# Staging gathered matrix pieces of four units in memory, with the first layer's sums moved to the end of the loop

**Profiler page.** How to read it: one execution, slowest core, us unless ns; L and a number is a source line. 1 busy time by engine, 2 the same in 40 slices (tenths; PEclk the granted TensorE clock), 3 DMA queues, 4 the chain that set the end, 5 groups by cost and what they waited for, 6 DMA issues and landing times.

```text
span 522.6 us, 14080 instructions
## 1 busy us (share of the span) xinstructions
PE 417.7 (80%) x5494; PEld 288.3 (55%) x5494; DVE 352.0 (67%) x838; ACT 153.9 (29%) x259; POOL 275.6 (53%) x337
## 2 busy tenths in 40 slices
PE   0884777878788999998899998998989924994991
PEld 0783767778785444444444444544444413893991
DVE  1553888879866266775786766768668766658746
ACT  4695878677343211011110111101111000111113
POOL 0555774767470557777677776777776250000000
PEclk9998555555555999999999998999999965897896
DMA  7979998885470898888978897887989000000001
GB/s 277 267 260 286 328 318 298 290 284 196 179 267 21 295 347 305 308 324 326 351 268 294 310 367 298 309 315 278 342 302 357 26 20 5 4 4 1 4 4 40
DMA packets 34486, 118.60 MB, mean 227 GB/s; under 512 B 13008, under 2 KB 19280, under 8 KB 21456
## 3 DMA queue, kind: packets, MB, share of 16 engines
q1 hardware_dynamic: 21120, 56.04, 32.4%
q0 software_dynamic: 13312, 61.75, 31.7%
HBM read 110.56 MB, written 18.87 MB: 248 GB/s over the span
## 4 chain that ended last, share of the span: by engine, by line
DMA 24%; PE 23%; DVE 19%; issue 15%; POOL 9%; ACT 6%; SPq 2%; DVEq 1%; POOLq 1%; ACTq 0%
DMA listed_f<-adjT,picks 7%; PE bank L1129 7%; PE bank L1131 7%; PE bank L1130 7%; DMA slots<-adj 5%; DMA gathered<-xw,gather_idx 5%; DMA row<-adj 4%; POOL slots L494 4%; DVE slots L729 4%; POOL gathered L508 3%; ACT slots L565 3%; POOL listed_f L485 2%; DMA r_pairs<-slots 2%; PE bank L1328 1%; DVE row L927 1%
## 5 line engine op out<-in xcount | busy, mean ns | idle before, releaser
L1129 PE MATMUL bank<-slots,listed 128*128 128x512 f16 x256 | 97.0, 379 | 0.0
L1130 PE MATMUL bank<-slots,listed 128*128 128x512 f16 x256 | 97.0, 379 | 0.0
L1131 PE MATMUL bank<-slots,listed 128*128 128x512 f16 x256 | 97.0, 379 | 0.0
L1187 PE MATMUL bank<-ident,slots 128*128 128x128 f16 x512 | 59.6, 310 | 41.5 <-ACT slots L565 40.5
L494 POOL DMA_INDIRECT slots<-r_pairs,picks x64 | 66.0, 1031 | 42.2 <-PE bank L1131 21.7
L1187 PEld LDWEIGHTS bank<-ident,slots 128*128 128x128 f16 x512 | 51.8, 145 | 45.1 <-ACT slots L565 29.8
L485 POOL DMA_INDIRECT listed_f<-adjT,picks x64 | 62.2, 972 | 22.3 <-issue 15.5
L508 POOL DMA_INDIRECT gathered<-xw,gather_idx x60 | 57.1, 952 | 26.0 <-issue 14.8
L626 ACT ACTIVATE listed<-listed_f,t_scaled 128x128 f16<-128x128 f32 x64 | 25.2, 400 | 104.1 <-DMA listed_f<-adjT,picks 100.9
L881 DVE SCALAR_TENSOR_TENSOR listed<-listed_f,t_scaled,listed 128x128 f16<-128x128 f32 x64 | 21.4, 350 | 46.1 <-ACT listed L626 42.5
L1129 PE MATMUL bank<-slots,at 128*128 128x64 f16 x512 | 50.1, 198 | 2.6 <-DVE slots L1045 2.6
(11 more groups left out here) (199 smaller groups left out, 984.9 us busy)
## 6 DMA issues: line engine op xcount, KB each, us to landing
r_pairs<-slots SPq DMA_DIRECT2D x16, 1024.0 KB, 9.6
slots<-r_pairs SPq DMA_DIRECT2D x16, 1024.0 KB
slots<-adj SPq DMA_DIRECT2D x10, 1024.0 KB, 8.5
row<-adj SPq DMA_DIRECT2D x6, 1024.0 KB, 7.0
listed_f<-adjT SPq DMA_DIRECT2D x16, 64.0 KB, 9.8
own_pairs<-listed SPq DMA_DIRECT2D x16, 64.0 KB, 9.3
own_l<-own_pairs SPq DMA_DIRECT2D x16, 64.0 KB
listed_f<-adjT,picks POOLq DMA_INDIRECT x64
```

What stands on the lines that cost most here:

```text
L1129: nc.tensor.matmul(acc, lhs_hi, rhs_hi, start=start, stop=False, skip_group_check=skip)
L1130: nc.tensor.matmul(acc, lhs_hi, rhs_lo, start=False, stop=False, skip_group_check=skip)
L1131: return nc.tensor.matmul(acc, lhs_lo, rhs_hi, start=False, stop=stop, skip_group_check=skip)
L1187: ins = nc.tensor.transpose(banks[t][:, :].bitcast(F16)[:, bass.ts(k, P)], nat[u][:, part, bass.ts(h * KB // 2 + k, P)], ident16[:, :])
```

**Timings so far.**

| | before |
|---|---|
| median of 3 runs | 520.39 us |
| profiled execution, its own time | 524.35 us |
| its span | 522.6 us |
| granted TensorE clock, mean | 0.838 |
| TensorE busy | 417.7 us, 80% |
| VectorE busy | 352.0 us, 67% |
| GpSimd busy | 275.6 us, 53% |
| ScalarE busy | 153.9 us, 29% |
| DMA issued by GpSimd | 61.75 MB, 31.7% of 16 engines |
| DMA issued by SyncE | 56.04 MB, 32.4% of 16 engines |

**Task.**

```python
def reference(x, adj, theta, W0, b0, t, W2, b2, W3):
    # layer 0: normalised polynomial of adj, four largest entries of each row
    S = laplacian(adj)                       # A * dinv[:, None] * dinv[None, :]
    S = I + S * sigmoid(theta[0]) + S @ S * sigmoid(theta[1])
    S = laplacian(S)
    S = S * (rank_in_row(S) < 4)
    x = layernorm(x + (S @ x) @ W0.T + b0)
    # layer 1
    x = layernorm(x + 1.0 - 0.1 * x - 0.01 * sum(x * (adj @ x), axis=1))
    # layer 2
    h = (adj @ x + x) / (rowsum(adj) + 1)
    x = layernorm(x + normalise(relu(concat(x, h) @ W2 + b2)))
    # layer 3
    return layernorm(x + (adj @ x) @ W3)
```

**Patch.** Unit 0's pieces are gathered as soon as the lists are there, before the waits for the stored rows. The pieces of units 2 to 5 are gathered ahead of the loop into the buffer `row`, stored from there in memory, and each unit's four pieces are later loaded from there by ScalarE's queue. VectorE, which writes `row`, starts unit 0 after the last of these stores. The feature gathers go between the third and the fourth slot, instead of behind the fourth. `LAG`, the distance in row blocks at which TensorE adds the first layer's sums, becomes 13.

```diff
-    LAG = 2
+    LAG = 13
+    STAGED = range(2, 6)
...
+        staged_f = row[:, :].rearrange("p (s b c) -> p s b c", b=UNIT, c=P)
...
             sp.dma_start(own, r_dram[0:P, :]).then_inc(own_loaded, 16)
+            for s in range(len(STAGED)):
+                sp.wait_ge(staged_gathered[s], 16 * UNIT)
+                sp.dma_start(staged_dram[s * P:s * P + P, :], row[:, s * UNIT * P:(s + 1) * UNIT * P]) \
+                    .then_inc(staged_stored[s], 16)
             with sp.Fori(1, KB) as i:
...
+            def gather_unit(v, h, best_of=None):
+
                 wait_apart(pool, picked, v + 1)
                 for b in range(UNIT):
...
+                    if b == UNIT - 1 and best_of is not None:
+                        gather_best(best_of)
+                    gather_piece(v, b, picks[h])
+                    gather_rows(v, b, picks[h])
+
+            def stage(v):
+
+                s = STAGED.index(v)
+                nc.gpsimd.tensor_copy(staged_picks[:, s], lists[:, bass.ds(slots_of(v), UNIT), :]).then_inc(picked, 1)
+                pool.wait_ge(picked, s + 2 + (v == STAGED[-1]))
+                for b in range(UNIT):
                     pool.indirect_dma_start(
...
+                        out=staged_f[0:SLOT, s, b, :], out_offset=None, in_=adjT,
+                        in_offset=bass.IndirectOffsetOnAxis(ap=staged_picks[:, s, b, 0:1], axis=0),
+                    ).then_inc(staged_gathered[s], 16)
...
             pool.wait_ge(lists_ready, 1)
+            pick(0, 0)
+            pool.wait_ge(picked, 1)
+            for b in range(UNIT):
+                gather_piece(0, b, picks[0])
             pool.wait_ge(slots_zeroed, 1)
             pool.wait_ge(xw_stored, 16)
             for u in range(DEPTH):
                 pool.wait_ge(r_stored[u], 16 * turns[u])
-            for h in range(2):
-                pool.wait_ge(own_stored[h], 16 * KB // 2)
             pool.wait_ge(tp_ready[3], KB)
-            pick(0, 0)
-            gather_unit(0, 0)
+            for b in range(UNIT):
+                gather_rows(0, b, picks[0])
+            more = unit_count(pool)
+            units, total = more + 1, more * KB + KB
+            stage(STAGED[0])
+            stage(STAGED[1])
+            stage(STAGED[2])
             pick(1, 1)
-            gather_unit(1, 1)
+            pool.wait_ge(picked, 5)
+            for b in range(UNIT):
+                gather_piece(1, b, picks[1])
+            stage(STAGED[3])
+            for b in range(UNIT):
+                gather_rows(1, b, picks[1])
             pool.wait_ge(lists_ready, 2)
-            pick(2, 0)
-            with pool.Fori(1, units * (KB // 2)) as pair:
+            for v in STAGED:
+                for b in range(UNIT):
+                    if b == UNIT - 1:
+                        gather_best(v - 2)
+                    gather_rows(v, b, staged_picks[:, STAGED.index(v)])
+            pick(STAGED[-1] + 1, 0)
+            with pool.Fori(STAGED[-1] // 2 + 1, units * (KB // 2)) as pair:
                 for h in range(2):
                     v = pair * 2 + h
-                    gather_unit(v, h)
+                    gather_unit(v, h, best_of=v - 2)
                     pick(v + 1, 1 - h)
-                    gather_best(v - 2)
...
+            def load_staged(v):
+
+                s = STAGED.index(v)
+                act.wait_ge(staged_stored[s], 16)
+                act.wait_ge(listed_ready, v * UNIT)
+                for b in range(UNIT):
+                    act.dma_start(listed_f[:, b, :], staged_dram[s * P:s * P + P, b * P:b * P + P]) \
+                        .then_inc(staged_loaded[b], 16)
+
+            for v in range(STAGED[-1]):
+                unit(v, after_first=v > 0)
+            with act.Fori(STAGED[-1], more * KB + (KB - 1)) as v:
                 unit(v)
...
             dve.wait_ge(g_ready, CH)
+            for s in range(len(STAGED)):
+                dve.wait_ge(staged_stored[s], 16)
             unit(0, after_first=False)
```

More of the change, by code:

```diff
@@ L80, in leave, with graph_layers @@
         self.base, self.n = self.start + turns * self.per, 0
-def graph_layers(nc, xT, x, adj, adjT, tables, theta, w0T, b0, w2, b2, w3, xw_dram, r_dram, own_dram, out):
+def graph_layers(nc, xT, x, adj, adjT, tables, theta, w0T, b0, w2, b2, w3, xw_dram, r_dram, own_dram, staged_dram, out):
     N, F = x.shape
@@ L126, in graph_layers @@
         picks = [sb(f"picks{h}", [SLOT, UNIT, 2], U32) for h in range(2)]
+        staged_picks = sb("staged_picks", [SLOT, len(STAGED), UNIT, 2], U32)
         more_units = sb("more_units", [P, 1], U32)
@@ L261, in graph_layers @@
         picked = sem("picked")
+        staged_gathered = [sem(f"staged_gathered{v}") for v in STAGED]
+        staged_loaded = [sem(f"staged_loaded{b}") for b in range(UNIT)]
+        staged_stored = [sem(f"staged_stored{v}") for v in STAGED]
         ident_ready = sem("ident_ready")
@@ L466, in _, with slots_of, pick @@
                 .then_inc(slots_zeroed, 1)
-            more = unit_count(pool)
-            units, total = more + 1, more * KB + KB
-            def pick(v, h):
+            def slots_of(v):
+                if isinstance(v, int) and v == 0:
+                    return 0
                 i = v // units
                 i = i if isinstance(i, int) else i.with_bounds(min_val=0, max_val=KB)
-                slot0 = i * KB + (v % units) * UNIT
+                return i * KB + (v % units) * UNIT
+            def pick(v, h):
+                slot0 = slots_of(v)
@@ L476, in pick, with gather_piece @@
                 nc.gpsimd.tensor_copy(picks[h][:, :, :], lists[:, bass.ds(slot0, UNIT), :]).then_inc(picked, 1)
-            def gather_unit(v, h):
-                first = isinstance(v, int) and v == 0
+            def gather_piece(v, b, idx):
+                if not (isinstance(v, int) and v == 0):
+                    wait_apart(pool, listed_ready, v * UNIT + (b + 1 - UNIT))
+                pool.indirect_dma_start(
+                    out=listed_f[0:SLOT, b, :], out_offset=None, in_=adjT,
+                    in_offset=bass.IndirectOffsetOnAxis(ap=idx[:, b, 0:1], axis=0),
+                ).then_inc(listed_loaded[b], 16)
@@ new lines, in gather_rows @@
+            def gather_rows(v, b, idx):
+                if not (isinstance(v, int) and v == 0):
+                    if b < UNIT - 1:
+                        wait_apart(pool, slot_used[b], v)
+                    else:
+                        wait_apart(pool, tile_ready, v * CH)
+                pool.indirect_dma_start(
+                    out=slots[0:SLOT, b].rearrange("p u n -> p (u n)"), out_offset=None, in_=r_dram,
+                    in_offset=bass.IndirectOffsetOnAxis(ap=idx[:, b, 1:2], axis=0),
+                    bounds_check=N - 1, oob_is_err=False,
+                ).then_inc(r_loaded[b], 16)
@@ L481, in gather_unit @@
+            def gather_unit(v, h, best_of=None):
                 wait_apart(pool, picked, v + 1)
                 for b in range(UNIT):
-                    if not first:
-                        wait_apart(pool, listed_ready, v * UNIT + (b + 1 - UNIT))
-                    pool.indirect_dma_start(
-                        out=listed_f[0:SLOT, b, :], out_offset=None, in_=adjT,
-                        in_offset=bass.IndirectOffsetOnAxis(ap=picks[h][:, b, 0:1], axis=0),
-                    ).then_inc(listed_loaded[b], 16)
@@ L624, in split_listed @@
                         act.wait_ge(tile_ready, v * CH)
-                act.wait_ge(listed_loaded[b], v * 16 + 16)
+                if isinstance(v, int) and v in STAGED:
+                    act.wait_ge(staged_loaded[b], STAGED.index(v) * 16 + 16)
+                else:
+                    skipped = 0 if isinstance(v, int) else len(STAGED)
+                    act.wait_ge(listed_loaded[b], v * 16 + (16 - skipped * 16))
                 nc.scalar.activation(listed[0:SLOT, b, HI, :], listed_f[0:SLOT, b, :], ACT.Copy,
@@ L632, in unit @@
                     split_listed(v + 1, b)
+                if isinstance(v, int) and v + 2 in STAGED:
+                    load_staged(v + 2)
                 if after_first:
@@ L640, in deviation0 @@
                     .then_inc(sd_ready, 1)
+            for h in range(2):
+                act.wait_ge(own_stored[h], 16 * KB // 2)
             for b in range(UNIT):
@@ L650, in _ @@
                 nc.scalar.mul(g_bc[:, bass.ts(q, CW)], G_BANKS[q][:, :], 1.0 / V_SCALE).then_inc(g_ready, 1)
-            unit(0, after_first=False)
-            with act.Fori(1, more * KB + (KB - 1)) as v:
+            def load_staged(v):
[8 more added lines that the diff above has]
+            with act.Fori(STAGED[-1], more * KB + (KB - 1)) as v:
                 unit(v)
@@ L1390 @@
     r_pairs = nc.dram_tensor("r_pairs", (n, 2 * n), F16, kind="Internal").ap()
+    staged_pieces = nc.dram_tensor("staged_pieces", (4 * P, 4 * P), F32, kind="Internal").ap()
     own_pairs = nc.dram_tensor("own_pairs", (n, 2 * P), F16, kind="Internal").ap()
```

(2 more changed lines are left out.)

**Effect.** The edit cost 8.5% of the run time.

The changed kernel takes 566.11 us (median of 4 runs, 561.57 to 570.82) against 518.88 us for the kernel before on the same chip (515.86 to 522.79): a ratio of 1.0852, 95% interval 1.0789 to 1.0915. It is 47 us slower. Its span is 569.0 us, against 522.6 us before; the two traces differ by 46.4 us, as much as the medians within 1 us.

A forecast was written before the change was run, and what follows sets the result against it. The prediction saw no single owner of the loop from unit 1 to 15: GpSimd's picks come 15.31 us apart, VectorE's scalings 15.9 us. Its terms, -6 - 5 + 7 - 3 - 1 = -8 us, gave 512 us, between 502 and 523.

The forecast's parts named there:

- Units 6 to 15 at 15.4 us a unit: Loop, units keeping twelve gathers: slack and earlier feature gathers hiding part of a landing, 10 x 0.5 = 5 us saved.
- Units 2 to 5 at 14.3 us a unit: Loop, staged units: four of twelve gathers leave GpSimd; products and gathered features set the pace, 4 x 1.6 = 6 us saved.
- The start, 7 us lost to a late scaling of unit 0: Before the loop: VectorE scales unit 0 only after the last staging store, near 188 us instead of 180.70, 7 us lost.
- Thirteen blocks of the first layer's sums moved behind the loop: After the loop: about 18 us of sums at full clock fill TensorE's wait, the clock does not fall, 3 us saved.
- Unit 0's pieces gathered earlier, 1 us saved: At the start: unit 0's pieces land sooner, 1 us saved.
- The strongest way to slower: Start and loop: store lands after 192 us, TensorE idles and loses its clock, loop keeps 15.9 us; 527 us in all.

**Why the prediction was wrong.**

The forecast was a gain of 8 us; the kernel lost 47. The main cause is the order of the gathers: GpSimd issues the four feature gathers ahead of the fourth slot's piece, and this closes a chain through VectorE's fixed order in the loop from unit 6 on, where a unit then takes 19.2 us in the mean and not 15.6. With only the features moved back behind the slot the changed kernel took 538.43 us and not 566.11; with only that move made in the kernel before, that kernel took 588.87 us and not 522.38; and with the fourth piece alone put ahead of the features, the changed kernel took 538.78 us.

- **Units 6 to 15 at 15.4 us a unit, since "the features asked for before the last slot hide part of a landing": this step failed.** It counted what the earlier features give to VectorE and not what the later piece takes from it. The piece now waits for indices that VectorE makes last in a unit, and VectorE splits that piece before its search, though the search doesn't need it. From new indices to the first gather 0.9 us, four feature gathers 5.00 us, landing of the piece 4.35 us in the mean (2.69 to 6.05), split and search 5.4 us, features 3.8 us, and the indices are new again: 19.5 us in a unit, where I had 15.4. The stretch from unit 5 to unit 15 (counted, as all stretches here, between VectorE's scalings of the two units' rows of products) was to save 5 us and lost 35.4. The order that makes the chain is seen in the code before any run: the split of the third and fourth piece is written ahead of the search. The Trainium skill's page "Perfetto Trace Analysis" says in its section on the tensor engine's instructions that ScalarE, VectorE and GpSimd work strictly first in, first out; the trace agrees: the search started 0.26 us after a split that had stood 8.08 us.
- **Units 2 to 5 at 14.3 us a unit, 6 us saved because four of their gathers are staged: half the size, and not by the staging.** From unit 1 to unit 5 a unit took 63.00 / 4 = 15.75 us against 65.82 / 4 = 16.46: 2.8 us saved in all. Their pieces come from memory, not from GpSimd, so the chain doesn't close there. But with the same staging and the features back behind the slot the stretch took 66.5 us, and 66.6 us when row block 1's rows were loaded earlier too, no less than before: VectorE's wait for the split pieces fell from 11.1 us to 3.3 and 2.9, and its wait for the gathered features rose from 3.2 us to 9.4 and 9.7. What saved time here is the earlier features, 61.5 to 63.0 us with them; that the direction came out was luck.
- **The start, 7 us lost to a late scaling of unit 0: about the right size in two traces of three, and partly for another reason.** VectorE could scale unit 0 at 185.49 us, even earlier than the 188 us that I gave. What I left out is SyncE's order: the load of row block 1's own rows stood behind the last staging store, was issued 11 us later than before, and TensorE waited for it. In the changed kernel's trace this wait was 12.5 us, and unit 1 came 12.7 us later than before. In the traces of the two kernels with the same start, the one with the features behind the slot and the one with the fourth piece ahead, the wait was 3.3 and 4.7 us, and unit 1 came 6.4 and 6.1 us later; why it differs so much is open. With the load issued ahead of that store, unit 1 followed unit 0 after 13.65 us again, as before, and the time with the features behind the slot fell from 538.43 to 528.62 us.
- **Thirteen blocks of the first layer's sums moved behind the loop, to keep the clock up there and save 3 us: none came.** The sums ran at full clock, about 28 ns a matmul and not 57, as forecast, and TensorE's waiting for features fell from 26.1 us to 3.3 us. The clock did fall, only later. But after the loop the end is set by the last row's features: the first layer's result was there 20.25 us after the last scaling (481.93 - 461.68), before 20.14 us (436.53 - 416.39), and from 482 to 486 us the clock was at 0.50 again. In the loop a wait of the same size came up: with the features behind the slot, TensorE waited 25.8 us for VectorE's scaling, before 5.1 us.
- **Unit 0's pieces gathered earlier, 1 us saved: not shown.** VectorE took up the second matrix-vector product, the step behind their split, at 162.39 us and not 162.94 as before, but at 162.61 to 166.87 us in the three kernels with these early gathers that were run besides.
- **The strongest way to slower** that I named was a staging store that lands after 192 us, with a loop kept at 15.9 us by the gathered features, at 527 us. The store was in time for a scaling at 185.49 us; TensorE did idle and lose its clock (0.67 in the mean from 180 to 195 us), but for the late load. The loop's new chain was not in it at all, so the price was 39 us short.

**What to carry to other kernels.**

Before moving an issue forward in one engine's queue, look at what it pushes back, and follow that item through the fixed order of the engine that consumes it until you are back at the issue you moved; if the walk closes within one turn of the loop, the period can't be shorter than its sum, however idle the engines are. An item of the next turn can stand ahead of what this turn hangs on: here the split of a piece of the next unit stood ahead of the search in a row that had been ready 8.6 us before, and on that search hung the next indices. Writing the split behind the search in VectorE's order would cut the same chain; that wasn't tried. And when a queue is given extra transfers at a start, check what stood behind them: a 256 KB store that waited for its gathers held back a 1 MB load.

**What I had not expected of the hardware.**

One gather of 64 KB, issued among gathers of 1 MB, took between 2.69 and 6.05 us from issue to landing in the chain of the changed kernel's units, while GpSimd's own share of it lasted 0.95 us. Put ahead of the four feature gathers instead of behind them, it took the time from 566.11 to 538.78 us: its place in the queue was worth far more than its bytes. The Trainium skill's page "Perfetto Trace Analysis" says, in its section on DMA instructions of GpSimd, that the window shown for such an instruction ends with the making of its descriptors and not with the data; the trace agrees, 0.95 us against up to 6.05.
